# Ending the edge sweeps at the last tile that holds rows

### What does this kernel compute?

```python
# layer 0: attention over edges, summed by src (4 heads of 64), then LayerNorm and a mixture of experts
e_ob  = sigmoid(s_src[src] + s_dst[dst] + att_b)
ev    = exp(e_ob - max(e_ob))
attn  = ev / segment_sum(ev, src)[src]
x     = x + concat([segment_sum(attn[:, l] * h_em[dst], src) for l in range(4)])
x     = x + shared_mlp(norm(x)) + top2_of_4_experts(norm(x))
# layer 1: mean over edges, summed by src, then a routed feed-forward on the top half of the nodes
feats = norm(x)
agg   = segment_sum(edge_weight[:, None] * feats[dst], src) / segment_sum(edge_weight, src)
x     = x + feats + relu(agg @ W.T + b)
x     = x + norm(x) + (y * weights placed on the 6249 highest router weights)   # y = gelu(xs @ w1 + b1) @ w2 + b2
```

### What was edited?

Empty tiles get no slots (nslots of TR and beyond is 0), and the last group has two tiles, 96 and 97. Its loop body is laid out once more behind the loop over groups, with six dense slices a tile instead of three. The semaphore that counts copied tiles is raised by two at the end, so that the waits for a whole group still hold. The number of groups, of dense slices and of output stores stays as it was.

```diff
--- before.py
+++ after.py
@@ -39,7 +39,7 @@
 MIN_SLOTS = 2048
 CHUNKS = (4, 4)
 RINGS = (8, 4)
-MAX_SLOTS = E + MIN_SLOTS * (T - 1)
+MAX_SLOTS = E + MIN_SLOTS * TR
 MAX_UNITS = tuple(MAX_SLOTS // (c * P) + 1 for c in CHUNKS)
 LOOK = 4
 ROWS_AT_ONCE = 4
@@ -307,6 +307,7 @@
             dve.wait_ge(totals_ready, 1)
 
             ch.link(dve.tensor_scalar(nslots[:, :], totals_ps[:, 0:T + 1], float(MIN_SLOTS), None, ALU.max))
+            ch.link(dve.memset(nslots[:, TR:T + 1], 0.0))
             ch.step(dve.memset(core.base_f[:, 0:1], 0.0))
             ch.link(dve.tensor_tensor_scan(core.base_f[:, 1:T + 1], nslots[:, 0:T], zeros[:, 0:T], 0.0, ALU.add, ALU.add))
             ch.link(dve.tensor_copy(start_i[:, :], core.base_f[:, :]))
@@ -668,35 +669,49 @@
 SLICES = 3
 
 
+def tiles_of(s):
+
+    return TR - s * QUAD if isinstance(s, int) and s == ST - 1 else QUAD
+
+
+def slices_at(slices, s, place):
+
+    n = QUAD // tiles_of(s)
+    return slices[n * place:n * place + n]
+
+
 def over_slices(core, eng, layer, visit, tile_end, slices, last_slices):
 
 
 
 
     def supertile(s, first):
-        for i in range(QUAD):
+        def dense(place):
+            if not first:
+                for piece in slices_at(slices, s, place):
+                    piece(s - 1)
+
+        for i in range(tiles_of(s)):
             t = s * QUAD + i
             lo, early = tile_cuts(core, eng, layer, t)
             visit(lo, t, i, "first")
             if not (first and i == 0):
                 tile_end(t - 1, (i - 1) % QUAD, s if i else s - 1, lo)
-            if not first:
-                slices[SLICES * i](s - 1)
+            dense(SLICES * i)
             with eng.Fori(lo + 1, early) as u:
                 visit(u, t, i, "inner")
-            if not first:
-                slices[SLICES * i + 1](s - 1)
+            dense(SLICES * i + 1)
             visit(early, t, i, "early")
             visit(early + 1, t, i, "late")
-            if not first:
-                slices[SLICES * i + 2](s - 1)
+            dense(SLICES * i + 2)
             visit(early + 2, t, i, "last")
 
     supertile(0, True)
     supertile(1, False)
-    with eng.Fori(2, ST) as s:
+    with eng.Fori(2, ST - 1) as s:
         supertile(s, False)
-    tile_end(T - 1, QUAD - 1, ST - 1, last_unit(core, eng, layer))
+    supertile(ST - 1, False)
+    tile_end(TR - 1, (TR - 1) % QUAD, ST - 1, last_unit(core, eng, layer))
     for piece in slices:
         piece(ST - 1)
     for piece in last_slices:
@@ -1249,6 +1264,8 @@
                     act.wait_ge(x1_ready, s)
                 act.wait_ge(agg_done, CH * (q_end + t + 1) + AHEAD)
                 nc.scalar.activation(agg[:, i, :], agg_ps[:, i % 2, 0:MSG0], ACT.Copy).then_inc(agg_copied, 1)
+                if isinstance(t, int) and t == TR - 1:
+                    act.sem_inc(agg_copied, T - TR)
 
             def load_x(s):
                 act.dma_start(xb[:, bass.ds(s % 2, 1), :, :].rearrange("p a i d -> p (a i) d"),
@@ -1678,19 +1695,24 @@
                 nc.scalar.activation(agg[:, i, :], agg_ps[:, i % 2, 0:D + 1], ACT.Copy).then_inc(agg_copied, 1)
 
             def supertile(s, first):
-                for i in range(QUAD):
+                def dense(pieces):
+                    if not first:
+                        for piece in pieces:
+                            piece(s - 1)
+
+                for i in range(tiles_of(s)):
+                    *before, after = [piece for n in range(SLICES) for piece in slices_at(slices, s, SLICES * i + n)]
                     _, early = tile_cuts(core, act, 1, s * QUAD + i)
-                    if not first:
-                        slices[SLICES * i](s - 1)
-                        slices[SLICES * i + 1](s - 1)
+                    dense(before)
                     tile_end(s * QUAD + i, i, s, early + 2)
-                    if not first:
-                        slices[SLICES * i + 2](s - 1)
+                    dense([after])
 
             supertile(0, True)
             supertile(1, False)
-            with act.Fori(2, ST) as s:
+            with act.Fori(2, ST - 1) as s:
                 supertile(s, False)
+            supertile(ST - 1, False)
+            act.sem_inc(agg_copied, T - TR)
             for piece in slices:
                 piece(ST - 1)
             for piece in late:
```

### Where does the old version spend its time?

One profiled execution on the slowest core, in us unless ns is written; L12 is line 12 of the kernel. 1 busy time (PEld: TensorE's weight loads), 2 busy tenths in 40 slices (PEclk: granted clock), 3 DMA queues, 4 the chain that ended last, 5 costly groups with the idle time before them and its releaser, 6 DMA issues. The chain is left out here.

```text
span 7295.4 us, 119410 instructions
## 1 busy us (share of the span) xinstructions
PE 4684.2 (64%) x19838; PEld 3169.0 (43%) x19839; DVE 4173.0 (57%) x16115; ACT 934.5 (13%) x2664; POOL 4819.7 (66%) x4839
## 2 busy tenths in 40 slices
PE   0133333333333488888888887875899998998981
PEld 0021221221221355555555555543666666666661
DVE  7755555555555466666666666653544444444434
ACT  0000000000000122222222222220111111111110
POOL 0277777777777577776666767644777777777740
PEclk9999999999999798998898989887999999999995
DMA  1000000000000322222222222253333333333344
GB/s 50 5 9 9 9 9 9 9 8 9 9 9 8 92 58 60 55 56 52 55 59 55 58 52 56 55 46 94 110 113 111 110 109 113 110 110 110 110 75 144
DMA packets 346186, 434.09 MB, mean 60 GB/s; under 512 B 173310, under 2 KB 253572, under 8 KB 345224
## 3 DMA queue, kind: packets, MB, share of 16 engines
q0 software_dynamic: 179968, 271.35, 16.9%
q1 hardware_dynamic: 112268, 107.15, 4.7%
q10 hardware_dynamic: 53628, 52.77, 2.2%
HBM read 376.76 MB, written 54.15 MB: 59 GB/s over the span
## 5 line engine op out<-in xcount | busy, mean ns | idle before, releaser
L634 POOL DMA_INDIRECT ring<-tab,idx x3248 | 3300.2, 1016 | 1284.5 <-issue 957.1
L467 POOL DMA_INDIRECT sorted<-rec,slot_at x1568 | 1502.5, 958 | 848.2 <-issue 537.0
L1133 PE MATMUL agg_ps<-msg,onehot 128*128 x4024 | 1219.4, 451 | 302.3 <-DVE msg L903 256.3
L1433 DVE TENSOR_SCALAR onehot<-niota,nrow,weight 128x128 f32<-128x128 f32 x2012 | 688.3, 366 | 1076.0 <-PE agg_ps L1548 962.0
L1548 PE MATMUL agg_ps<-ring,onehot 128*128 x4024 | 1032.7, 405 | 231.9 <-SPq L1409 175.9
L1133 PEld LDWEIGHTS agg_ps<-msg,onehot 128*128 128x128 f32 x4024 | 811.1, 216 | 553.6 <-issue 438.4
L1548 PEld LDWEIGHTS agg_ps<-ring,onehot 128*128 128x128 f32 x4024 | 777.2, 200 | 482.7 <-issue 375.5
L570 PE MATMUL counts_ps<-onehot,not_before 128*128 128x101 bf16 x1568 | 386.1, 267 | 561.6 <-DVE slot_f L497 561.6
L482 DVE TENSOR_SCALAR onehot<-iota_f,rows 128x101 bf16<-128x101 f32 x1568 | 402.9, 284 | 471.3 <-PE counts_ps L570 375.4
L577 PE MATMUL counts_ps<-onehot,before 128*128 128x101 bf16 x1568 | 384.4, 272 | 300.6 <-DVE onehot L482 300.5
L878 DVE TENSOR_TENSOR onehot<-niota,nrow 128x256 f32<-128x256 f32 x1006 | 423.2, 425 | 193.9 <-PE agg_ps L1133 162.4
(11 more groups left out here) (257 smaller groups left out, 4945.2 us busy)
## 6 DMA issues: line engine op xcount, KB each, us to landing
chunk_rows<-chunk_row_numbers SPq DMA_DIRECT2D x103, 512.0 KB
ring<-tab,idx POOLq DMA_INDIRECT x3248
sorted<-rec,slot_at POOLq DMA_INDIRECT x1568, 2.1
xb<-in_x ACTq DMA_DIRECT2D x25, 512.0 KB
tab<-rows ACTq DMA_DIRECT2D x25, 512.0 KB
base<-x ACTq DMA_DIRECT2D x25, 512.0 KB
base<-base SPq DMA_DIRECT2D x25, 512.0 KB, 4.0
out_rows<-base ACTq DMA_DIRECT2D x25, 512.0 KB, 2.8
```

The lines of the kernel that those rows point to most:

```text
L467: nc.gpsimd.indirect_dma_start(core.sorted, bass.IndirectOffsetOnAxis(ap=slot_at[:, s:s + 1], axis=0), rec[:, s, :], None).then_inc(scatte ...
L634: core.nc.gpsimd.indirect_dma_start(ring[:, slot, 0:width], None, table, bass.IndirectOffsetOnAxis(ap=idx[:, slot:slot + 1], axis=0))\
L1133: nc.tensor.matmul(out, onehot[:, c, :], msg[:, bass.ds(q % 2, 1), c, :].rearrange("p a m -> p (a m)"), start=place == "first" and c == 0, ...
L1433: dve.tensor_scalar(onehot[:, c, :], core.niota[:, i % 2, :], core.nrow[:, bass.ds(q * CH + c, 1)], weight[:, bass.ds(q * CH + c, 1)], ALU ...
```

### How fast was the old version?

| what | value |
|---|---|
| time, three runs | 7316.96 us median, 7308.76 to 7326.08 |
| profiled execution | 7297.16 us, its span 7295.4 us |
| busy: TensorE, VectorE, ScalarE, GpSimd | 4684.2, 4173.0, 934.5, 4819.7 us |
| sums of layer 0 (L1133), first and last matmul | 2434.9 and 4912.8 us |
| sums of layer 1 (L1548), first and last matmul | 5000.5 and 7068.2 us |
| score matmuls of layer 0 (L1117), the whole span | 172.7 us for 2020 instructions |
| gathers of both layers (L634) | 3248, 1016 ns each |
| ScalarE idle before its tanh at 4894.23 us (tile 99) | 18.77 us |
| mean DMA share, 4820 to 4830 us, and 3500 to 4000 us | 0.87, and 0.24 |
| first matmul of the selection's count (L1827) that the chain shows | after 7126 us |

### What did the forecast say?

Both sweeps were taken as bound by TensorE and the gather, message and one-hot chain before it. The gain was 126.7 - 13 - 17 - 10, about 87 us, taken as 83: 7234 us, range 7212 to 7260.

### Faster or slower?

Change in run time: -1.4%.

| | before | changed |
|---|---|---|
| median | 7314.91 us (4 runs, 7308.76 to 7326.08) | 7212.47 us (4 runs, 7195.94 to 7241.70) |
| ratio | | 0.9863, 95% interval 0.9827 to 0.9898 |
| span of the profiled execution | 7295.4 us | 7217.4 us |
| gathers (GpSimd), sum matmuls (TensorE, both layers) | 3248, 8048 | 3184, 7888 |

The kernel is faster by 102 us, with an interval of 75 to 127 us. The profiled pair shows 78 us. From here a tile is said to end when ScalarE copies its sum out of PSUM, as in the earlier trace rows.

What follows compares the result with a forecast made beforehand.

Steps and rivals of the forecast that it cites:

- The path: Both sweeps: paced by TensorE and the gather, message and one-hot chain before it, with every tile on the path.
- what goes away: Tiles 98 and 99 of both sweeps: 71.9 us in layer 0 and 54.8 us in layer 1, 126.7 us together.
- the half for layer 0: Layer 0, tiles 96 and 97: half of a group's 26 us of dense work crowds in, 13 us back.
- the surplus over two ordinary tiles: Tiles 98 and 99: 126.7 us exceeds two ordinary tiles because gathers of empty slots keep the DMA engines nearly full.
- Half a group's dense work comes back: Tiles 96 and 97: dense slices that ran under tiles 98 and 99 return 13 us in layer 0, 17 in layer 1.
- 10 us for waits and code: Both layers: some 10 us back for closer-spaced slices' waits and for group code laid out again and run once.
- nothing for the last group: Behind each sweep: the last group's slices, the selection and the sorting stay as they are, so no time was added.
- The other side: Both layers: six slices a tile become waits as long as a whole group alone, unrolled code starts slowly; about 7335 us; slower 0.02.

### Why was the prediction right, and where its terms were not?

The forecast was 7234 us, from 7212 to 7260, and faster; the first four runs gave 7212.47 us, just above the lower bound, and four more of the same code 7208.10 us, just under it. The path was right, and so was what goes away; of what comes back, the half for layer 0 was mis-sized and 7.4 us stood at nothing, and the errors cancelled.

**The main cause.** The two tiles without rows, 98 and 99, leave both sweeps, and with them two costs. One is the work of two ordinary tiles. The other is slow DMA: all empty slots pointed at row 0 of the table, and gathers of this one row took 0.72 us a packet where gathers of real edges took 0.10 us. With all 100 tiles kept and only the row numbers of the empty slots made different, the kernel went from 7304.99 to 7262.47 us, 42.5 us. Tiles 98 and 99 then took 50.2 us in layer 0 and 39.5 us in layer 1, in place of 71.9 and 54.8 us. The change takes away all 126.7 us. What comes back is 18.2 and 12.8 us of dense slices in tiles 96 and 97 and 7.4 us between the layers, so that 88.3 us are left in the traces, beside 97 us (7304.99 - 7208.10) in the medians, whose interval, 0.982 to 0.988, is 88 to 131 us.

**What goes away, 126.7 us.** Read from the copies of tiles 97 and 99, and right: both stretches are gone, and from the last tile of layer 1 to the end nothing came back (226.8 and 226.5 us). The prediction put the surplus over two ordinary tiles down to empty slots that fill the DMA engines. That was an argument from a share of 0.87; the run with spread rows shows it, and shows that it is the repeated row and not the number of slots.

**Half a group's dense work comes back, 13 us in layer 0 and 17 us in layer 1.** The prediction took from the profile that a group holds 26 us of TensorE's dense work in layer 0 and 34 us in layer 1, and halved both, as six of 12 slices move. The slices did crowd into tiles 96 and 97, but the size for layer 0 was wrong. There the two tiles went from 47.8 to 66.0 us, and against the 46.8 us that they take without the repeated row it is 19.2 us. The step that failed is the halving: half of the slices is not half of the work. These are TensorE's dense matmuls of the kernel before, from 3500 to 4000 us:

```profile
L1139 PE MATMUL bank<-xt,w_up 128*128 128x512 f32 x120 | 59.2, 632 | 0.0
...
L1139 PE MATMUL bank<-w_down,h 128*128 128x256 f32 x120 | 31.5, 401 | 0.0
L1139 PE MATMUL bank<-w_down_bias,coef_t 5*128 5x256 f32 x40 | 13.9, 426 | 0.0
L1183 PE MATMUL bank<-h,w_expert 128*64 128x512 f32 x40 | 11.9, 725 | 0.0
L1196 PE MATMUL bank<-coef_t,w_spread 5*128 5x512 f32 x20 | 9.9, 612 | 3.8 <-ACT coef_t L1320 3.8
L1139 PE MATMUL bank<-h,w_up 128*128 128x512 f32 x20 | 9.4, 592 | 0.0
L1139 PE MATMUL bank<-w_gate,xt 128*128 128x4 f32 x80 | 9.2, 248 | 0.0
L1148 PE MATMUL bank<-ident_f,xn 128*128 128x128 f32 x40 | 5.2, 273 | 0.0
L1191 PE MATMUL bank<-ident_f,coef 128*5 128x128 f32 x20 | 3.0, 273 | 0.0
```

The six slices that ran under tiles 98 and 99 hold all of these rows but those of w_down, its bias and xn. That is 102.6 of 153.2 us, two thirds (the rows overlap a little, so only their share is used), and two thirds of the 26 us of a group are an estimated 17 us. With three slices a tile and these six run bare behind the last visit they took 17.2 us, with TensorE busy for 16.29 us of it. Crowded, they cost some 2 us more. In layer 1 the tiles went from 44.8 to 57.6 us, only 12.8 us; against the 40.4 us without the repeated row it is 17.2 us, the size forecast. The estimate was right for undisturbed tiles; the missing 4.4 us are what the repeated row already cost the old tiles 96 and 97.

**10 us for waits and code, and nothing for the last group.** The waits are in the numbers above; what the code laid out once more costs was not measured by itself. Another 7.4 us came where the prediction had put nothing: it said that the slices of the last group stay as they are. Their work did, their time did not. These windows behind the last tile of layer 0, two of 10 us and then the first 50 us, of the kernel before and of the changed one, show it in the granted clock (third number from the right):

```profile
4923.23:4933.23 10.00, 8.33 (x39) 6.46 (x38) 5.56 (x25) 3.16 (x6) 0.00 (x0) 0.83 0.01 2
4933.23:4943.23 10.00, 10.00 (x23) 4.86 (x23) 1.85 (x12) 3.95 (x8) 0.00 (x0) 0.83 0.00 0
...
4913.23:4963.23 50.00, 43.97 (x131) 24.77 (x131) 21.51 (x83) 12.37 (x23) 0.00 (x0) 0.83 0.03 11
```

```profile
4885.40:4895.40 10.00, 9.07 (x24) 5.66 (x22) 3.02 (x8) 2.63 (x5) 0.00 (x0) 0.50 0.00 0
4895.40:4905.40 10.00, 9.31 (x27) 5.88 (x26) 3.12 (x21) 1.50 (x4) 0.00 (x0) 0.61 0.00 0
...
4875.40:4925.40 50.00, 44.05 (x112) 24.48 (x113) 20.86 (x82) 12.48 (x23) 0.00 (x0) 0.70 0.03 11
```

In the changed kernel TensorE ran at 1.2 GHz for most of those 20 us, and in 50 us it was as busy as before but got through fewer matmuls (112 against 131). In the two traces with all tiles the clock over the first 50 us was 0.83 and the gap between the layers 109.4 and 109.5 us; in the three with crowded slices the clock was 0.70, 0.70 and 0.74 and the gap 116.8, 116.8 and 115.6 us. An estimate from these numbers, 50 x (0.83 - 0.70) / 0.83, gives 7.8 us, and 5.4 us at 0.74, where 7.4 and 6.2 us were measured. So the lower clock would account for the longer gap. Neither that nor what made the clock fall was tried by itself.

**The sum.** Forecast to come back: 40 us. Measured: 18.2 + 12.8 + 7.4 = 38.4 us, with layer 0 underestimated (25.6 against 13 and half of the 10) and layer 1 overestimated (12.8 against 17 and the other half). The total was right because the errors cancelled. From 87 us I had shaved to 83 us without a reason in the profile, and the forecast sat on the high side. The remaining distance of the 88.3 us to the medians, about 9 us, is just inside their interval and is not explained.

**The other side.** That six slices a tile would turn into a chain as long as a whole group alone in both layers did not come true: crowding costs 31 us over both layers against the kernel before. In layer 0 the slices came back in full, but as TensorE's own work and not as waits: 19.2 us crowded against 17.2 us bare. With three slices a tile and the other six behind the last visit the kernel took 7218.88 us, layer 0's end was 4.0 us shorter and layer 1's 9.3 us longer than with six a tile. Crowding hides work only in layer 1.

### What carries over to other kernels?

Work on padding is not cheap because its result is thrown away. Look at the indices that padding uses before counting its tiles: here spreading them was worth 42.5 us with no work removed, and the two cures overlap, as after the change it was worth nothing that could be measured (7204.72 against 7208.10 us).

When work that ran under removed work is moved, price the very pieces that move by their own rows, and not by their share of the count: here 6 of 12 slices held two thirds of a group's dense matmuls, 17 us and not 13. Then look whether the neighbours into which it moves have time to hide it.

### What did the runs show of the hardware?

- Gathers that repeat one row of device memory are slow as DMA work: 926 packets and 1.01 MB kept 83.6% of 16 engines busy for 50 us, where 1056 packets to different rows took 13.4%. In layer 1, with rows of 1 KB, GpSimd's queue stood at 91.8% for 4.62 MB in 60 us. The granularity, the same bytes or the same stretch of memory, was not tried.
- A store on another queue suffers with them: ScalarE's store of the table, issued at 4867.86 us, released VectorE at 4889.28 us, 21.4 us later; with spread rows, issued at 4883.09 us, it had landed before VectorE asked at 4888.04 us. The store's own packets were not slower: its 528 packets took 5.9% of the 16 engines from 4867 to 4892 us, and in the same window 6.4% with spread rows. The Trainium skill, "DMA: Bandwidth & Descriptors", section "Queues, rings and completion order", says that each DMA engine serves its queues in turn, one packet at a time. By that rule each packet of the store waits for slow packets of the gathers, and not for their whole backlog; the trace agrees in that the store took long although its own queue held nothing else, but it does not separate the two.
- The middle of layer 0, 95 tiles with the same loop body, took from 2336.9 to 2355.8 us in six profiled executions. A single pair of traces can therefore hide or feign some 15 us there; the ends repeated within 1.2 us in the two traces of the changed kernel.
